# Expert stage of a graph layer: five parts in one ordered instruction program behind the second edge sum, instead of four parts with separate phases

## The edit

The node tiles are cut into parts of 24, 22, 20, 18 and 16 instead of 32, 28, 20 and 20. All parts are routed, scattered and put through the experts by riders of the second sum, whose step loop runs on for 40 steps behind the 104 with gathers (before, 4); a new rider does all 50 combinations there, one move per 9 slots from step 104 on, with the last part's 8 scatters placed behind the first 11 combinations. The slot tiles keep their pace (3 a step, 5 slots apart); their stages lie further apart: hidden layer 6 slots behind the turn instead of 2, GELU 7 instead of 3, W2 12 instead of 5, bias add 14 instead of 7, store 15 instead of 8. Slot tiles placed before step 108 read their expert's W1 from device memory, later ones copy it from a resident copy. The phases and their barriers are gone. There are 240 slot tiles instead of 232.

```diff
-ROUTED_AT = [39, 67, 87]
-SCATTERED_AT = [42, 70, 90]
-EXPERTS_AT = [51, 78]
+ROUTED_AT = [31, 53, 73, 91, 107]
+SCATTERED_AT = [34, 56, 76, 94]
+EXPERTS_AT = [42, 64, 83, 101, 116]
+STREAMED_TO = 108
+MOVES_FROM, MOVE_SLOTS, COMBINED_FIRST = 104, 9, 11
+DRAIN = 40
 ROWS16 = 112
-PART_TILES = [32, 28, 20, 20]
+PART_TILES = [24, 22, 20, 18, 16]
...
-                for n in range(NS):
-                    par = n % 2
-                    pool.wait_ge(indexed, n + 1)
-                    pool.wait_ge(held, n + 1)
-
-                    nc.gpsimd.tensor_tensor(self.held[:, 0:1], self.held[:, 1:2], self.held[:, 1:2],
-                                            ALU.add).then_inc(held, 1)
+                def step(n, par, r):
+                    if live(n, 0, NS):
+                        pool.wait_ge(indexed, n + 1)
+                        pool.wait_ge(held, n + 1)
+
+                        nc.gpsimd.tensor_tensor(self.held[:, 0:1], self.held[:, 1:2], self.held[:, 1:2],
+                                                ALU.add).then_inc(held, 1)
                     for e in range(EPT):
                         k = par * EPT + e
-                        nc.gpsimd.indirect_dma_start(
-                            self.rows[:, k, :], None, table,
-                            bass.IndirectOffsetOnAxis(ap=idx[par][:, e:e + 1], axis=0)).then_inc(got[k], 16)
+                        if live(n, 0, NS):
+                            nc.gpsimd.indirect_dma_start(
+                                self.rows[:, k, :], None, table,
+                                bass.IndirectOffsetOnAxis(ap=idx[par][:, e:e + 1], axis=0)).then_inc(got[k], 16)
                         for rider in riders:
-                            rider.pool(pool, n, e)
+                            rider.pool(pool, n, e, summed)
+                steps(step)
                 for rider in riders:
                     rider.pool_end(pool)
 
...
-    def route(self, part, mover=None):
...
-    def move_alone(self, mover):
...
-    def beside(self, movers, kind, stages, tiles, ring):
...
-    def experts(self, part, movers):
...
-class Scatter(Mover):
...
-class Combine(Mover):
...
+                if part < len(SCATTERED_AT):
+                    at = SCATTERED_AT[part] * k.EPT + i * 8 + 7
+                else:
+                    at = MOVES_FROM * k.EPT + (COMBINED_FIRST + i) * MOVE_SLOTS
+                self.todo[at] = (m, part, first + 2 * i)
...
-        u = self.due(n, e, -16)
-        if u is not None:
+        u = self.due(n, e, -13)
...
-        u = self.due(n, e, 8)
+        u = self.due(n, e, 15)
...
-        u = self.due(n, e, 5)
+        u = self.due(n, e, 12)
...
+        u = self.due(n, e, 6)
+        if u is not None:
+            pe.wait_ge(s["xT"], u + 1)
+            if u < self.streamed:
+                pe.wait_ge(self.W1_in[u % 4], u // 4 * 16 + 16)
+            else:
+                pe.wait_ge(s["W1"], u - self.streamed + 1)
+            if u > 0:
+                pe.wait_ge(s["hT"], u * k.HC)
+            for c in range(k.HC):
+                for a in range(2):
+                    mm = nc.tensor.matmul(self.hbank[:, c * P:(c + 1) * P],
+                                          self.W1[u % 4][:, a * k.H + c * 128:a * k.H + (c + 1) * 128],
+                                          self.xT[u % 2][:, a, :], start=(a == 0), stop=(a == 1))
+            mm.then_inc(s["h"], 1)
...
-        u = self.due(n, e, 2)
-        if u is not None:
-            pe.wait_ge(s["xT"], u + 1)
...
-        u = self.due(n, e, 3)
+        u = self.due(n, e, 7)
...
-        u = self.due(n, e, 1)
+        u = self.due(n, e, 5)
...
-        u = self.due(n, e, 7)
+        u = self.due(n, e, -5)
+        if u is not None and u >= self.streamed:
+            if u == self.streamed:
+                dve.wait_ge(self.W1_loaded, 16 * k.NE)
+            if u % 2 == 0 or u == self.streamed:
+                dve.wait_ge(self.routes.routed, self.part[u] + 1)
+                self.W1_ids = self.expert_ids(mybir.EngineType.DVE, u)
+            dve.wait_ge(s["h"], u - 3)
+            nc.vector.tensor_copy(self.W1[u % 4], k.W1e[:, ds(self.W1_ids[u % 2] * (2 * k.H), 2 * k.H)]).then_inc(s["W1"], 1)
+        u = self.due(n, e, 14)
...
+    def wait_part(self, eng, part):
+
+        pairs = sum(self.k.slot_tiles[:part + 1]) // 2
+        for b in range(2):
+            eng.wait_ge(self.y_st[b], 32 * len(range(b, pairs, 2)))
...
+class Combines(Rider):
+    def __init__(self, k, gate, experts, out):
+        self.k, self.gate, self.experts, self.out = k, gate, experts, out
+        self.x_in, self.fetched, self.stored = ([k.sem(f"combine_{n}{b}") for b in range(2)] for n in (
+            "x_in", "fetched", "stored"))
+        self.summed, self.done, self.held = (k.sem("combine_" + n) for n in ("summed", "done", "held"))
+        rows = lambda take: take(2 * k.C)[0:P].rearrange("p (b c) -> p b c", c=k.C)
+        take = k.carve(k.onehot[0][:, :, :].rearrange("p a b -> p (a b)"))
+        self.ya, self.yb = ([rows(take) for _ in range(2)] for _ in range(2))
+        take = k.carve(k.rows_flat[:, 0:k.EPT * k.F])
+        self.x2 = [rows(take) for _ in range(2)]
+        self.word = k.extra[0:1, 1792:1794]
+        pairs = [(part, first + i) for part, (first, tiles) in enumerate(k.parts) for i in range(0, tiles, 2)]
+        self.pairs, self.todo = len(pairs), {}
+        scattered = k.parts[-1][1] // 2
+        for m, (part, tile) in enumerate(pairs):
+            place = m if m < COMBINED_FIRST else m + scattered
+            self.todo[MOVES_FROM * k.EPT + place * MOVE_SLOTS] = (m, part, tile)
+        assert max(self.todo) + 20 < (k.NS + DRAIN) * k.EPT
+    def due(self, n, e, after):
+        return self.todo.get(n * self.k.EPT + e - after, (None, None, None))
+    def sp(self, sp, n, par, r, e):
+        k = self.k
+        m, part, tile = self.due(n, e, 14)
+        if m is not None:
+            sp.wait_ge(self.done, m + 1)
+            move_rows(sp, k.pair_rows(self.out, tile), self.x2[m % 2], self.stored[m % 2])
+        m, part, tile = self.due(n, e, 1)
+        if m is not None:
+            if m > 1:
+                sp.wait_ge(self.stored[m % 2], m // 2 * 32)
+            else:
+                sp.wait_ge(self.held, m + 2)
+            for b in range(2):
+                sp.wait_ge(self.gate.x2_st[b], tile // 2 * 32 + 32)
+            move_rows(sp, self.x2[m % 2], k.pair_rows(k.d_x2, tile), self.x_in[m % 2])
+    def sp_end(self, sp):
+        for b in range(2):
+            sp.wait_ge(self.stored[b], 32 * len(range(b, self.pairs, 2)))
+    def pool_start(self, pool):
+        self.k.nc.gpsimd.memset(self.word, 0.0).then_inc(self.held, 1)
+    def pool(self, pool, n, e, summed):
+        k, nc = self.k, self.k.nc
+        m, part, tile = self.due(n, e, 0)
+        if m is None:
+            return
+        b = m % 2
+        if m == 0:
+            pool.wait_ge(summed, k.NS * 2 + 2)
+        if m > 1:
+            pool.wait_ge(self.done, m - 1)
+        self.experts.wait_part(pool, part)
+        pool.wait_ge(self.held, m + 1)
+        nc.gpsimd.tensor_tensor(self.word[:, 0:1], self.word[:, 1:2], self.word[:, 1:2], ALU.add).then_inc(self.held, 1)
+        for h in range(2):
+            for c, y in enumerate((self.ya, self.yb)):
+                nc.gpsimd.indirect_dma_start(
+                    y[b][:, h, :], None, k.d_ys[part],
+                    bass.IndirectOffsetOnAxis(ap=k.slots[:, c, tile + h:tile + h + 1], axis=0)).then_inc(self.fetched[b], 16)
+    def dve(self, dve, n, par, r, e):
+        k, nc = self.k, self.k.nc
+        m, part, tile = self.due(n, e, 12)
+        if m is None:
+            return
+        b = m % 2
+        dve.wait_ge(self.fetched[b], m // 2 * 64 + 64)
+        nc.vector.tensor_tensor(self.ya[b], self.ya[b], self.yb[b], ALU.add).then_inc(self.summed, 1)
+        dve.wait_ge(self.x_in[b], m // 2 * 32 + 32)
+        dve.wait_ge(self.summed, m + 1)
+        nc.vector.tensor_tensor(self.x2[b], self.x2[b], self.ya[b], ALU.add).then_inc(self.done, 1)
...
-        k.aggregate("agg2", k.t_g2, [mixer, gate, routes, scatters, experts], drain=4)
-        k.end_phase()
-        last = len(PART_TILES) - 1
-        k.route(last)
-        k.end_phase()
-        k.experts(last - 1, [Scatter(k, [last]), Combine(k, list(range(last - 1)), out)])
-        k.end_phase()
-        k.experts(last, [Combine(k, [last - 1], out)])
-        k.end_phase()
-        k.move_alone(Combine(k, [last], out))
+        combines = Combines(k, gate, experts, out)
```

More of the change, by code:

```diff
@@ L135, in inverse_std @@
         self.nc.scalar.activation(out, out, ACT.Exp, scale=-0.5).then_inc(done, 1)
[L137 to L142, removed]
     def pipeline(self, eng, stages, tiles, ring=2, last=None):
@@ L201, in allocate @@
         self.slots = self.sb("slots", [P, 2, NT], I32)
-        self.WE, self.HC = 2 * H + H // 128, H // 128
+        self.HC = H // 128
         W2 = NE * self.HC * C
@@ L207, in allocate @@
```

(206 more changed lines are left out.)

115 lines of the change are left out of this document (removed).

## The program it belongs to

```python
xn = layernorm(x)
h1 = relu(gcn_conv(xn, W1, b1))          # gather rows by src, sum them by dst
x = x + gcn_conv(h1, W2, b2) + mix(xn)   # mix: linear attention, LN, MLP, LN
xf = layernorm(x)
idx = top_k(xf @ Wg + bg, 2)
mask = one_hot(idx, 8).sum(-2)
h = gelu(einsum('td,edh->teh', xf, W1e) + b1e)
y = einsum('teh,ehd->ted', h, W2e) + b2e
x = x + einsum('ted,te->td', y, mask)
```

## The kernel as it stood

| | before |
|---|---|
| median of 3 runs, us | 5604.8 (5591.49 to 5609.62) |
| profiled execution: own time / span, us | 5614.09 / 5612.4 |
| PE, PEld busy | 69%, 57% |
| DVE, ACT, POOL busy | 37%, 25%, 68% |
| mean granted TensorE clock | 0.738 of full speed |
| DMA, mean over the span | 110 GB/s |

### Profiler output for the unedited kernel

The page is one execution under the profiler, slowest core; times in us unless marked ns, Lnnn a source line. Parts: engine busy times, 40 slices in busy tenths (PEclk is TensorE's granted clock), DMA queues, the critical chain, the costliest instruction groups (busy, mean ns, idle before and its releaser), DMA issues. The chain is left out here.

```text
span 5612.4 us, 67022 instructions
## 1 busy us (share of the span) xinstructions
PE 3894.6 (69%) x20300; PEld 3226.0 (57%) x20300; DVE 2093.5 (37%) x5285; ACT 1419.7 (25%) x3576; POOL 3843.3 (68%) x4518
## 2 busy tenths in 40 slices
PE   5777877666666667665777664478875887755694
PEld 4656766555555555554555443367764776644684
DVE  7733333444444444443554222122231232222232
ACT  2341111222222222222222000033432433321231
POOL 2236777777777777776777777776677767756534
PEclk9958897666666666666776555588886988867897
DMA  2143333333333333333333223355554656435544
GB/s 79 50 130 100 106 96 90 88 87 87 87 87 86 88 88 88 88 84 100 89 91 85 72 71 91 98 170 164 166 170 131 174 170 179 130 104 146 137 129 112
DMA packets 482698, 615.31 MB, mean 110 GB/s; under 512 B 131004, under 2 KB 397675, under 8 KB 481995
## 3 DMA queue, kind: packets, MB, share of 16 engines
q1 hardware_dynamic: 324680, 341.36, 20.9%
q0 software_dynamic: 157696, 269.98, 18.8%
HBM read 447.87 MB, written 162.64 MB: 109 GB/s over the span
## 5 line engine op out<-in xcount | busy, mean ns | idle before, releaser
L712 POOL DMA_INDIRECT gathered_rows<-g_table,idx x3328 | 3162.6, 950 | 982.2 <-issue 959.7
L730 PE MATMUL bank<-onehot,gathered_rows 128*128 128x128 f32 x6656 | 1771.3, 376 | 1123.4 <-DMA gathered_rows<-g_table,idx 1109.8
L730 PEld LDWEIGHTS bank<-onehot,gathered_rows 128*128 128x128 f32 x6656 | 1287.1, 248 | 1578.4 <-DMA gathered_rows<-g_table,idx 1102.1
L775 DVE TENSOR_TENSOR aggT<-aggT,bank 128x128 f32 x416 | 120.2, 289 | 1418.4 <-PE bank L730 1411.6
L752 DVE TENSOR_TENSOR onehot<-bank,dstT 128x2048 f32<-128x2048 f32 x208 | 475.0, 2284 | 0.2 <-issue 0.2
L2239 PE MATMUL bank<-nodes,aggT 128*125 x1088 | 327.2, 453 | 141.8 <-ACT aggT L2287 140.2
L2239 PEld LDWEIGHTS bank<-nodes,aggT 128*125 128x125 f32 x1088 | 228.3, 221 | 202.7 <-issue 167.0
L1315 POOL DMA_INDIRECT onehot<-expert_out_rows,work x200 | 252.8, 1264 | 55.6 <-issue 55.6
L133 ACT ACTIVATE work<-work,eps_ln 125x1 f32<-125x1 f32 x300 | 88.4, 295 | 792.6 <-DVE work L1636 628.9
L2132 POOL DMA_INDIRECT expert_in_rows<-work,slots x160 | 190.9, 1193 | 44.1 <-issue 40.3
L1124 PE MATMUL bank<-work,gathered_rows 128*128 128x125 f32 x1536 | 220.7, 305 | 0.1
(11 more groups left out here) (239 smaller groups left out, 5860.2 us busy)
## 6 DMA issues: line engine op xcount, KB each, us to landing
gathered_rows<-g_table,idx POOLq DMA_INDIRECT x3328, 2.6
aggT<-in_ffn_W SPq DMA_DIRECT2D x76, 512.0 KB
nodes<-in_ffn_W SPq DMA_DIRECT2D x68, 512.0 KB
expert_in_rows<-zeros SPq DMA_DIRECT2D x116, 250.0 KB
work<-expert_in_rows SPq DMA_DIRECT2D x116, 224.0 KB
expert_out_rows<-aggT SPq DMA_DIRECT2D x68, 224.0 KB
xnT_tiles<-gathered_rows SPq DMA_DIRECT2D x100, 125.0 KB
more<-xnT_tiles SPq DMA_DIRECT2D x100, 125.0 KB
```

What stands on the lines that cost most here:

```text
L712: nc.gpsimd.indirect_dma_start(self.rows[:, k, :], None, table, bass.IndirectOffsetOnAxis(ap=idx[par][:, e:e + 1], axis=0)).then_inc(got[k ...
L730: mm = nc.tensor.matmul(window[w][:, 0:G], self.rows[:, k, :], onehot[par][:, e, :], start=(e % WIN == 0), stop=(e % WIN == WIN - 1))
L775: nc.vector.tensor_tensor(at, at, window[w][:, 0:G], ALU.add).then_inc(added, 1)
```

## Timing with the edit

Faster: a run takes 4.5% less time than it did.

| | before | after |
|---|---|---|
| median, us | 5598.89 (5591.49 to 5609.62, 4 runs) | 5345.54 (5339.06 to 5348.96, 4 runs) |
| ratio, 95% interval | | 0.9545 [0.9523, 0.9566] |
| profiled span, us | 5612.4 | 5347.2 |
| end of the last gather, us | 4944.7 | 4890.4 |
| from there to the end, us | 667.7 | 456.8 |

The kernel is faster by 4.55%. The spans differ by 265 us: 54 us lie in the stream of gathers, which carries more work than before and still ends earlier, and 211 us behind it.

What follows compares the result with a forecast made beforehand. The prediction took GpSimd's gathers to bound the kernel until 4944.7 us, then tiles and moves one behind the other. From 5605 us it took 235 for overlapping them and added 10 in the stream: 5380 us, range 5315 to 5465.

Steps and rivals of the forecast that it cites:

- the overlap: Behind the last gather, GpSimd's moves and TensorE's slot tiles side by side: 432 us instead of 667, a gain of 235.
- the phases before: Kernel before, behind the last gather: TensorE's tiles and GpSimd's moves said to lie one behind the other, 667 us.
- the later stages of the tiles: In the stream, later lags take away most of TensorE's GELU waits, about balancing the load of 29 more tiles.
- the stream: Stretch of GpSimd's gathers: two more scattered pairs cost 12 us, more tiles and later lags about balance; 10 us added.
- the drain step: Behind the last gather, 3 tiles and 1.8 moves, 11.2 and 11.3 us, engines waiting for each other: 12.7 us a step.
- The tail's sum: Behind the last gather: 26 steps 330 us, 12 moves alone 77, last gates, start and last store 25; 432 us.
- The floor: The whole kernel's least time by GpSimd alone: about 5330 us.
- The rival: In the drain each step costs both loads' sum, 22.5 us; 33 steps take 740 us, time 5690 us; slower given 0.03.

## Looking back

### Why the prediction was right about the whole and wrong in two of its terms

The forecast was 5380 us, 225 us saved. The median is 5345.5 us, 253 us less than before.

**The main cause is the overlap, as forecast.** Before, GpSimd's row moves and TensorE's expert tiles filled 668 us of phases after the second edge sum, overlapping only in part. After, they run side by side in 457 us. With everything of the change kept but the 50 combinations put behind the last tile, the kernel took 5588.8 us, 0.9958 of the kernel before: 231 of the 255 us that the ratio of 0.9545 stands for (0.0455 of 5600) are gone. So all the rest of the change, barriers and phases gone included, is worth 24 us without it. With GpSimd idle the tiles went no faster (290 matmuls in 50 us, 295 beside the moves), so the overlap costs TensorE nothing.

**Misread: the phases before.** The forecast said that there the two loads lay one behind the other. That holds for part of them. From 4983 to 5320 us 40 moves and 41 tiles stood side by side, one tile for each move, and TensorE stood 142 us, 21 times, until a tile's rows were loaded. SyncE, which loads them in its own program order, stood 188 us in the same stretch behind adds and stores of the moves. From 5320 us on 55 tiles took 3.9 us each with only 10 moves beside them, and 10 moves came last, alone. So the change did not bring a first overlap but an even mix, 1.8 moves for 3 tiles, with loads that are never late on TensorE behind the last gather. What the even mix would give in the phases of before was not run.

**Much of the gain needs the later stages of the tiles, too.** The forecast used them only to cancel the load of more tiles in the stream. With the old distances back in the changed kernel it took 0.9842 of the time before: 166 us of the 255 are gone. The last gather ends 55 us later, and the time behind it is 113 us longer, as a tile there takes 6.03 us instead of 4.46. Each of the two sums, 231 and 166 us, is measured with the other part in place, so they don't add up to the whole; the distances alone, in the phases of before, gave 63 us (0.9887).

**Wrong: the stream, forecast 10 us later, ended 54 us earlier.** The step at fault was that more tiles in the stream would eat what the distances give back. GpSimd's gathers are that stream's bound (1.25 us each), and before it lost 57 us to late indices. VectorE copies the indices of a step only behind TensorE's sums of the step before, and TensorE stood 140 us before W2 for GELU. With the new distances alone in the kernel before the last gather ended at 4885.3 us instead of 4944.7, both waits were gone, and that kernel took 0.9887 of the time; with the old ones in the changed kernel it ended at 4945.8 us. TensorE had room for 29 more tiles as soon as it no longer stood still: with them and two more scatters of two node tiles each, forecast at 12 us, the stream ended 5 us later (4890.4) than with the distances alone.

**Mis-sized: the drain step, 12.7 us forecast, 13.4 measured.** The 11.2 us of matmuls were right, but not what comes on top. I took it for engines hindering each other; halving the fetches left the step as it was (288 matmuls in 50 us). It is TensorE's order. Tiles stand at slots 0, 5 and 10 of 16, and with the hidden layer 6 slots and W2 12 slots behind the turn, once in three tiles two hidden layers follow with only a turn between, and the second waits 1.10 us for GELU to free the one bank; two W2 products likewise wait 0.61 us. With W2 at 13 the order alternates, stretches run at 11.2 us a step (11.6 on average), and the kernel takes 0.9471 of the time before, 41 us less than the change (25 us by the spans of the two profiled runs). With W2 at 10 and the hidden layer at 5 every W2 stood behind its own tile's hidden layer with only a turn between, waited 1.58 us, and the kernel was 108 us slower than the change.

**The tail's sum.** Forecast: 330 us of steps, 25 for start and end, 77 for the last 12 moves, 432. Measured: the first 45 moves, 25.3 steps, would be 339 us at 13.4 us a step; about 31 more at the start, as the first 11 moves, 6.2 steps, took 114 us (4890.5 to 5004.4) beside the last gates and the last routing; 89 us from 5258.5 us to the end for 13 moves and the last store: 459, where the trace has 457. The stream's miss of 64 us one way and the tail's of 25 us the other make 39 us; the median lies 35 us below the forecast.

**The floor.** The forecast named about 5330 us as GpSimd's floor. It is none: it was reckoned from the end of the stream before, and the kernel with W2 at 13, whose stream ends at 4900.6 us, took 5321.4 us.

**The rival, each drain step the sum of both loads (22.5 us a step, 5690 us), did not occur.** The step took 13.4 us. GpSimd is held to the tiles' pace all the same: from 5100 to 5258 us moves open 7.5 us apart, alone 6.2 to 6.3. Its waits for VectorE before a move came to 67 us from 4910 to 5250 us, the longest (10.3 us) at the start.

**The clock.** TensorE was granted 1.00 of full speed, 2.4 GHz, from 5000 to 5250 us, where it was busy 43 to 44 of 50 us. Before, beside the moves from 5100 to 5300 us, it was busy 59 of 100 us, stood 6 to 7 us after every second tile, and was granted 0.74 and 0.80: a hidden layer took 3.62 us right after such a wait and 1.95 us one tile later. The Trainium skill, "TensorE: Matmul & The Clock Gate", Part 1, says that the throttled state is the default and that activity releases it. The trace agrees: 0.50 at the end with TensorE idle, 1.00 beside the steady tiles. The new distances are not what buys it, for with the old ones in the changed kernel TensorE was busy 70 of 100 us and the grant was 1.00 as well. No run prices the clock by itself.

### What to carry to other kernels

Two stages that lean on different engines are worth putting side by side even in one fixed program order: 231 us here. The tiles were not slowed, and the moves went at the tiles' pace. Here the work per step was nearly equal on both engines (11.2 and 11.3 us); a fixed mix that fits less well, one tile for each move, left TensorE standing for its loads in the kernel before. Before the step time is sized, write down the order that slot distances make on each in-order engine and look for each instruction whose input comes from the one just before it; one slot of distance was worth 25 to 41 us, and a plausible "even" choice cost 108 us. Where a gather stream is bound by the issuing engine, ask whether the other engine is full or merely standing: here the one that stood took 29 more tiles for at most 5 us.

### What the runs showed that was not expected

A combination with two fetches instead of four was not 3 us shorter: openings of moves stood 3.5 to 7.4 us apart, as each waits for the adds of the last but one, whose buffers it uses. There the adds had waited 19.2 us for the fetches to land and 24.6 us for the plain load of the nodes' rows, issued behind an earlier store. The chain through the two buffers, not the issue, set the pace; with four fetches the issue does (6.2 to 6.3 us). Whether a third pair of buffers would change either was not tried.
